# One maximum instruction for two heads' attention scores, over two neighbouring PSUM banks

## Chip, cores and metric

One core of one Trainium2 chip. The metric is the device time of one launch, in microseconds. Engines: PE (matrix products), DVE (vector), ACT (activation functions), POOL, SP (issues the DMAs). Each runs its own queue in order; semaphores order them among each other.

## The reference

A layer over `x` of shape (32, 512, 256), float32. What matters here is the attention, for each of 32 batch elements, 16 heads of 16 features, 512 positions:

```python
scores = jnp.einsum('bthd,bshd->bhts', q, k) * softmax_scale
attention = jax.nn.softmax(scores, axis=-2)
post = jnp.einsum('bhts,bshd->bthd', attention, v)
post = jax.nn.gelu(post, approximate=False) / math.sqrt(S)
```

The softmax runs over t (axis -2), so each row of a score tile with s on the partitions and t on the free axis has its own maximum and sum. Around it: a LayerNorm before, the projections, output projection, residual, LayerNorm, a feed-forward layer (256 to 1024 to 256, gelu), LayerNorm, residual; then a second feed-forward layer with LayerNorm before it and its output scaled by the router's top-2 sum.

## The kernel before

The kernel keeps all weights in SBUF and goes over the 32 elements in a software pipeline. `body(i)` on every engine works on three elements at once: the attention and first dense part of element i (`cur`), the projections of i + 1 (`nxt`), and the second part (lin2, the last LayerNorms, router, second feed-forward layer) of i - 1 (`prv`, `m`). Products are kept exact to float32 by splitting each operand in a high and a low part, so a product is three matmuls.

The attention is 64 tiles, t = 0 to 63, in 16 groups of 4. A tile is 128 keys x 512 queries of one head. Per tile:
- PE: `scores(t)` writes bank t % 4 of four score banks, one matmul (L438). It waits for the exp of tile t - 4, which frees the bank.
- DVE: `find_max(t)` waits for that score and writes the negated row maximum to `negmax` (L766), one instruction per tile.
- ACT: `exp(t)` waits for the maximum, reads the bank, writes `E` (eight slots) and the row sum to `Z` (L643). The first exp of a group also waits until V products have freed the slots of the group before last.

Per group: DVE inverts the four sums (`invert_z`, L770, writes `rZ`) and scales the rows of V (`scale_v`, L782, writes `vpad`). It does so for group g - 1 at t = 4g + 3, ahead of that tile's maximum. PE then adds the V product of group g - 1 (`add_pv`, L450, eight matmuls in the trace) behind score 4g + 5.

The rest of the pipeline is placed by hand into this stretch. `PLACES` gives PE's other work between scores (L417 and L382: slots of lin2, "W2 slots"; L389: transposes; L406: q and k projections into `ql`; L397: V projections; L510: router). ACT evacuates what these leave (L617, L627, L631) behind a given exp, and DVE computes the low parts (`lo_part`, L750, L756, L761) three tiles later. `LN_AT` places the residual adds (L799), the LayerNorm statistics (L726) and aggregates (L733) of `prv` at t = 33 to 51, and `keep_v` (L792) is at t = 60 and 68. POOL splits the input of lin2 in high and low parts (L1001, L1003) in the first half of the stretch, adds a shift (L1029, twice), and normalises from t about 35 on (L949 to L959, then products and sums of 128 x 512, L1018 and L1022), released by the aggregates.

Behind the last V product the dense stretch begins: gelu of the attention, splits, output projection, LayerNorm 1, lin1, and the second feed-forward layer of `prv`.

Of the kernel before, what the change touches and what calls it, by code (L numbers as in the profile page):

```python
# [7 lines left out]
F32 = mybir.dt.float32  # L8
F32R = mybir.dt.float32r
ACT = mybir.ActivationFunctionType  # L10
ALU = mybir.AluOpType
AX = mybir.AxisListType

P = 128
# [10 lines left out]
def build(nc, x, wqk, wv, wo, w1, w2, f1, f2, wr, bqk, bl1, bf1, rows, gb, ident_in, masks_in, out):  # L25
    B, S, D = x.shape
# [8 lines left out]
    T = 4 * G  # L35
# [3 lines left out]
    ctx = ExitStack()  # L39
    with ctx:  # L40
        def sb(name, shape, dt=F32):
            return ctx.enter_context(nc.sbuf_tensor(name, shape, dt))

        def sem(name):
            return ctx.enter_context(nc.semaphore(name))
# [43 lines left out]
        negmax = sb("negmax", [P, T])  # L89
# [17 lines left out]
        rq = sb("rq", [P, CH, 2])  # L107
        wsum = sb("wsum", [P, CH])

        SB = [ctx.enter_context(nc.psum_tensor(f"score{j}", [P, S], F32)) for j in range(4)]  # L110
        PV = ctx.enter_context(nc.psum_tensor("pv", [P, S], F32))
        QL = ctx.enter_context(nc.psum_tensor("ql", [P, S], F32))
        BL = [ctx.enter_context(nc.psum_tensor(f"bl{j}", [P, S], F32)) for j in range(2)]
        FFN1_BANKS = (SB[2], SB[3], QL, PV)
        q_scr = nc.dram_tensor("q_scratch", [2, HALF, 2 * HD, S], F32, kind="Internal").ap()
# [36 lines left out]
        s_max = sem("max_found")  # L152
# [82 lines left out]
        def place_behind(t, lag):  # L235

            for at in range(3):
                gr, rest = divmod(t - lag - (2, 4, 5)[at], 4)
                if rest == 0 and (gr, at) in PLACES:
                    yield PLACES[gr, at]  # L240
# [6 lines left out]
        def stages(i):  # L247

            if not isinstance(i, int):
                return True, True, True  # L250
            return i + 1 < B, 0 <= i < B, i >= 1
# [122 lines left out]
        def _(pe):  # L374
# [9 lines left out]
            def transposes(bank, src):  # L384

                for kt in range(KT):
                    for c in range(2):
                        at = (kt * 2 + c) * P
                        mm = pe.transpose(bank[:, at:at + P], src[:, c, kt * P:(kt + 1) * P], ident[:])  # L389
                return mm  # L390

            def token_major(dst, src, c, w):

                n = 0
                for kt in range(KT):
                    for a, b in HL:
                        mm = pe.matmul(dst, src[:, a, kt, c * P:(c + 1) * P], w[:, b, kt, :], start=(n == 0),  # L397
                                       stop=(n == 3 * KT - 1))
                        n += 1
                return mm  # L400

            def feature_major(dst, src, w, m, kts=range(KT)):

                for kt in kts:
                    for a, b in HL:
                        mm = pe.matmul(dst, w[:, b, kt, m * P:(m + 1) * P], src[:, a, kt, :],  # L406
                                       start=(kt == 0 and (a, b) == HL[0]), stop=(kt == KT - 1 and (a, b) == HL[-1]))
                return mm
# [14 lines left out]
            def body(i):  # L423
# [3 lines left out]
                def scores(t):  # L427
# [8 lines left out]
                    else:  # L436
                        pe.wait_ge(s_exp, T * i + t - 3)
                    pe.matmul(SB[j][:], kst[:, par, j, sc * P:(sc + 1) * P], qst[:, 4 * half + j, :],  # L438
                              start=True, stop=True).then_inc(s_score, 1)
# [115 lines left out]
                def y1_transposes(pr):  # L555
                    pe.wait_ge(s_ya[0], 2 * i + pr + 1)
                    transposes(SB[pr], y1[:, 2 * pr:2 * pr + 2, :]).then_inc(s_yt, 1)

                def lin1(k):
# [4 lines left out]
                    if k >= 4:  # L564
                        pe.wait_ge(s_l1g, 8 * i + k - 3)
                    feature_major(SB[k % 4][:], aT, W1, k).then_inc(s_l1, 1)

# [4 lines left out]
                if cur:  # L572
                    for pr in range(2):
                        for c in range(2):
                            if pr == 0 and c == 0:
                                pe.wait_ge(s_exp, T * (i + 1))
                                pe.wait_ge(s_plo, 2 * (i + 1))
                            mm = token_major(SB[pr][:, c * D:(c + 1) * D], aT, 2 * pr + c, Wo)
                        mm.then_inc(s_op, 1)
# [28 lines left out]
        def _(act):  # L608
            def body(i):
# [23 lines left out]
                def exp(t):  # L633
# [7 lines left out]
                    elif t % 4 == 0:  # L641
                        act.wait_ge(s_pv, G * i + t // 4 - 1)
                    act.activation(E[:, t % ES, :], SB[t % 4][:], ACT.Exp, bias=negmax[:, t:t + 1],  # L643
                                   accum_out=Z[:, t // 4, t % 4:t % 4 + 1]).then_inc(s_exp, 1)
# [49 lines left out]
        def _(dve):  # L694
# [47 lines left out]
            def body(i):  # L742
                nxt, cur, prv = stages(i)
                m = i - 1

                def lo_part(kind, n):

                    if kind == "A" and nxt:
                        dve.wait_ge(s_athi, 2 * (i + 1) + n + 1)
                        dve.tensor_tensor(tT_pair(aT, 1, n), banked(QL), tT_pair(aT, 0, n).bitcast(F32),  # L750
                                          ALU.subtract).then_inc(s_atlo, 1)
                    if kind == "Q" and nxt and n % 2 == 1:
                        job = n // 2
                        tile = (0, 2, 1, 3)[job]
                        dve.wait_ge(s_qkhi, 4 * (i + 1) + job + 1)
                        dve.scalar_tensor_tensor(qkhl[:, job // 2, job % 2, 1, :], QL[:], bqk_c[:, tile:tile + 1],  # L756
                                                 qkhl[:, job // 2, job % 2, 0, :].bitcast(F32), ALU.add,
                                                 ALU.subtract).then_inc(s_qklo, 1)
                    if kind == "N" and prv:
                        dve.wait_ge(s_nthi, 2 * m + n + 1)  # L760
                        dve.tensor_tensor(tT_pair(nT, 1, n), banked(BL[0]), tT_pair(nT, 0, n).bitcast(F32),  # L761
                                          ALU.subtract).then_inc(s_ntlo, 1)

                def find_max(t):
                    dve.wait_ge(s_score, T * i + t + 1)
                    dve.tensor_reduce(negmax[:, t:t + 1], SB[t % 4][:], AX.X, ALU.max, negate=True).then_inc(s_max, 1)  # L766

                def invert_z(gr):
                    dve.wait_ge(s_exp, T * i + 4 * gr + 4)
                    dve.reciprocal(rZ[:, gr % 2, :], Z[:, gr, :]).then_inc(s_rz, 1)  # L770

                def scale_v(gr):

                    half, sc, par, h0 = head_of(gr, 0)
                    if gr >= 2:
                        dve.wait_ge(s_pv, G * i + gr - 1)
                    else:
                        reached(dve, s_pv, G * i + gr - 1)
                    dve.wait_ge(s_rz, G * i + gr + 1)
                    if gr == 0:  # L780
                        dve.wait_ge(s_v, 2 * (i + 1))
                    dve.tensor_tensor(vpad[:, gr % 2, par, :, par * HD:(par + 1) * HD], v[:, sc, h0:h0 + 7:2, :],  # L782
                                      rZ[:, gr % 2, :].unsqueeze(2).to_broadcast([P, 4, HD]),
                                      ALU.mult).then_inc(s_vpad, 1)

                def keep_v(pr):

                    dve.wait_ge(s_vp, 2 * (i + 1) + pr + 1)
                    if cur:
                        dve.wait_ge(s_vpad, G * i + 14 + 2 * pr)  # L790
                    bias = gains[:, 5:6, :].to_broadcast([P, 2, D])
                    dve.tensor_tensor(v[:, 2 * pr:2 * pr + 2, :, :].rearrange("p c h d -> p c (h d)"),  # L792
                                      (BL[1], QL)[pr][:].rearrange("p (c d) -> p c d", c=2), bias,
                                      ALU.add).then_inc(s_v, 1)
# [6 lines left out]
                for t in range(T + TAIL + 4):  # L801
                    if cur and t % 4 == 3 and 7 <= t < T + 4:
                        invert_z(t // 4 - 1)
                        scale_v(t // 4 - 1)
                    if cur and t < T:
                        find_max(t)
                    for place in place_behind(t, 3):
                        lo_part(*place)
                    if nxt and t in (60, 68):
                        keep_v((t - 60) // 8)  # L810
                    if prv and t in LN_AT:
                        step, n, pr = LN_AT[t]
                        if step == "add":
                            add_lin2(pr)
                        if step == "stats":
                            if n == 2:
                                dve.wait_ge(s_r2, 2 * m + pr + 1)
                            else:
                                dve.wait_ge(s_x1, 2 * m + pr + 1)
                            ln_stats(n, (y1, x1)[n - 2], pr)  # L820
                        if step == "aggr":
                            ln_aggr(n, m, pr)
# [286 lines left out]
```

## Time and profile before

| | |
|---|---|
| median of 3 runs | 3476.16 us (3475.63 to 3479.26) |
| the profiled execution | 3475.99 us, its span 3474.2 us |
| mean granted clock of PE | 0.986 |
| PE busy | 3209.4 us (92%) |
| DVE busy | 2682.8 us (77%) |
| ACT busy | 2219.6 us (64%) |
| POOL busy | 1638.7 us (47%) |
| DMA | 29.5% of 16 engines' span, 79 GB/s |

The span runs from the first to the last instruction on the core. Busy shares are averages over the span. A matmul's end is modelled, so the distance of starts tells more on PE than the lengths. The elements in the middle of the run repeat each other to within some hundredths of a microsecond; the rows below are of the sixteenth, whose first score starts 1624.60 us into the span.

### The profile page before, as it was taken

What the parts mean: (1) busy time and instruction counts of PE and PEld (TensorE: products, weight loads), DVE (VectorE), ACT (ScalarE), POOL (GpSimd) and SP (SyncE); (2) the same over time, 40 slices, a digit from 0 to 9 for tenths busy, and PEclk for the clock granted to TensorE, in tenths of its full rate; (3) what the DMA queues carried; (4) which work ended last, traced back from release to release, by engine and by line L of the source; (5) the groups of instructions that cost most, each with busy time, mean ns of one, the idle gap of its engine ahead of it and who ended that gap; (6) DMA issues with size and microseconds to landing.
All of it is one profiled execution on the core that took longest, in us unless ns stands there. A gap on an engine that the chain in (4) does not pass through costs nothing. (4 is left out here: it accounts for less than half of the span.)

```text
span 3474.2 us, 66665 instructions
## 1 busy us (share of the span) xinstructions
PE 3209.4 (92%) x19200; PEld 2260.1 (65%) x19200; DVE 2682.8 (77%) x5811; ACT 2219.6 (64%) x5184; POOL 1638.7 (47%) x2094
## 2 busy tenths in 40 slices
PE   5799999999999999999999999999999999999997
PEld 2566667666667666667666677666676666676656
DVE  5578787778777788877788877787877787777872
ACT  3556766667766667766667666667666677666672
POOL 4344454444454444545444544444544444544443
PEclk9899999999999999999999999999999999999998
DMA  5333322333322333222333223333223333223300
GB/s 161 85 92 86 91 70 58 91 91 85 91 58 67 88 90 85 82 58 79 91 85 91 74 59 85 91 85 91 68 60 91 91 85 89 56 72 86 86 19 19
DMA packets 170655, 276.30 MB, mean 80 GB/s; under 512 B 13668, under 2 KB 62952, under 8 KB 169960
## 3 DMA queue, kind: packets, MB, share of 16 engines
q1 hardware_dynamic: 170472, 274.61, 29.5%
q14 instruction: 159, 1.30, 0.1%
q8 instruction: 24, 0.39, 0.1%
HBM read 173.89 MB, written 100.66 MB: 79 GB/s over the span
## 5 line engine op out<-in xcount | busy, mean ns | idle before, releaser
L766 DVE TENSOR_REDUCE negmax<-score 128x1 f32<-128x512 f32 x2048 | 1328.7, 680 | 392.6 <-PE score L438 388.0
L643 ACT ACTIVATE E<-score,negmax 128x512 f32<-128x512 f32 x2048 | 1391.0, 687 | 285.1 <-DVE negmax L766 179.7
L438 PE MATMUL score<-qst,kst 128*128 128x512 f32 x2048 | 841.6, 445 | 69.4 <-ACT E L643 58.6
L438 PEld LDWEIGHTS score<-qst,kst 128*128 128x128 f32 x2048 | 374.8, 188 | 576.9 <-ACT E L643 417.3
L949 POOL TENSOR_SCALAR veps<-mv 128x2 f32<-128x2 f32 (+1 forms) x224 | 67.6, 302 | 1244.7 <-DVE mv L733 1238.8
L450 PE MATMUL pv<-E,vpad 128*32 128x512 f32 x4096 | 552.8, 612 | 54.4 <-DVE vpad L782 50.5
L417 PE MATMUL bl<-F,hs 128*128 128x256 f32 x3072 | 413.3, 282 | 48.6 <-DVE hs L863 48.6
L417 PE MATMUL bl<-W,hs 128*128 128x256 f32 x3072 | 442.0, 281 | 2.7 <-POOL hs L1003 2.6
L417 PEld LDWEIGHTS bl<-W,hs 128*128 128x128 f32 x3072 | 423.1, 188 | 29.6 <-POOL hs L1003 5.0
L417 PEld LDWEIGHTS bl<-F,hs 128*128 128x128 f32 x3072 | 388.6, 188 | 79.8 <-DVE hs L863 68.8
L643 ACT ACTIVATION_READ_ACCUMULATOR E<-score,negmax 128x1 f32 x2048 | 409.4, 200 | 0.0
L406 PE MATMUL score<-aT,W 128*128 128x512 f32 x1536 | 359.9, 394 | 1.4 <-DVE aT L888 1.4
L1001 POOL TENSOR_SCALAR hs<-g 128x512 fp32r<-128x512 f32 x256 | 159.4, 623 | 413.6 <-PE bl L417 349.5
L1003 POOL TENSOR_TENSOR hs<-g,hs 128x512 fp32r<-128x512 f32 x256 | 329.4, 1287 | 21.4
L406 PEld LDWEIGHTS score<-aT,W 128*128 128x128 f32 x1536 | 288.0, 189 | 63.5 <-DVE aT L888 1.8
L684 ACT ACTIVATE g<-score,bl_c 128x512 f32<-128x512 f32 x256 | 176.6, 690 | 200.7 <-PE score L406 200.7
L863 DVE TENSOR_TENSOR hs<-g,hs 128x512 fp32r<-128x512 f32 x256 | 259.7, 1014 | 8.8
L406 PE MATMUL ql<-aT,Wqk 128*128 128x512 f32 x768 | 229.3, 408 | 19.7 <-DVE qkhl L756 18.3
L861 DVE CAST hs<-g 128x512 fp32r<-128x512 f32 x256 | 159.3, 622 | 106.5 <-PE bl L417 84.1
L782 DVE TENSOR_TENSOR vpad<-v,rZ 128x64 f32<-128x64 f32 x512 | 212.7, 415 | 24.6
L406 PE MATMUL score<-nT,F 128*128 128x512 f32 x768 | 207.1, 414 | 0.0
L450 PEld LDWEIGHTS pv<-E,vpad 128*32 128x32 f32 x4096 | 80.8, 108 | 192.4 <-DVE vpad L782 139.0
(106 smaller groups left out, 4114.6 us busy)
## 6 DMA issues: line engine op xcount, KB each, us to landing
qst<-q_scratch SPq DMA_DIRECT2D x256, 256.0 KB, 5.2
kst<-k_scratch SPq DMA_DIRECT2D x256, 256.0 KB, 4.1
k_scratch<-qkhl SPq DMA_DIRECT2D x192, 256.0 KB
q_scratch<-qkhl SPq DMA_DIRECT2D x128, 256.0 KB
xa<-in_x SPq DMA_DIRECT2D x32, 512.0 KB, 3.4
x<-in_x SPq DMA_DIRECT2D x32, 512.0 KB, 3.3
out<-x SPq DMA_DIRECT2D x64, 256.0 KB, 2.2
E<-in_f SPq DMA_DIRECT2D x2, 1024.0 KB, 9.0
```

Source lines behind the costliest of these rows:

```text
L406: mm = pe.matmul(dst, w[:, b, kt, m * P:(m + 1) * P], src[:, a, kt, :], start=(kt == 0 and (a, b) == HL[0]), stop=(kt == KT - 1 and (a, b) ...
L417: mm = pe.matmul(dst, hs[:, k % 2, a, at], w[:, b, k, :], start=(k == 0 and c == 0 and (a, b) == HL[0]), stop=False, skip_group_check=True)
L438: pe.matmul(SB[j][:], kst[:, par, j, sc * P:(sc + 1) * P], qst[:, 4 * half + j, :], start=True, stop=True).then_inc(s_score, 1)
L450: mm = pe.matmul(PV[32 * j:32 * j + 32, :], vpad[:, gr % 2, par, j, :], E[:, (4 * gr + j) % ES, :], start=(gr % 8 == 0), stop=(gr % 8 == 7))
L643: act.activation(E[:, t % ES, :], SB[t % 4][:], ACT.Exp, bias=negmax[:, t:t + 1], accum_out=Z[:, t // 4, t % 4:t % 4 + 1]).then_inc(s_exp, 1)
L684: act.activation(g[:, k, :], SB[k % 4][:], ACT.Gelu, bias=bl1_c[:, k:k + 1]).then_inc(s_l1g, 1)
L766: dve.tensor_reduce(negmax[:, t:t + 1], SB[t % 4][:], AX.X, ALU.max, negate=True).then_inc(s_max, 1)
L782: dve.tensor_tensor(vpad[:, gr % 2, par, :, par * HD:(par + 1) * HD], v[:, sc, h0:h0 + 7:2, :], rZ[:, gr % 2, :].unsqueeze(2).to_broadcast ...
L861: dve.tensor_copy(hs[:, k % 2, 0, :], g[:, k, :]).then_inc(s_n2hi, 1)
L863: dve.tensor_tensor(hs[:, k % 2, 1, :], g[:, k, :], hs[:, k % 2, 0, :].bitcast(F32), ALU.subtract).then_inc(s_n2lo, 1)
L1001: pool.tensor_scalar(hs[:, k % 2, 0, :], g[:, k, :], 1.0, 0.0, ALU.mult, ALU.add).then_inc(s_f2hi, 1)
L1003: pool.tensor_tensor(hs[:, k % 2, 1, :], g[:, k, :], hs[:, k % 2, 0, :].bitcast(F32), ALU.subtract).then_inc(s_f2lo, 1)
```

## The change

The four score banks become two PSUM tensors of two banks each. `find_max` runs for odd t only: it waits for score t (and with it score t - 1, which is ahead of it on PE), and one `tensor_reduce` over [128, 2, 512] writes two columns of `negmax`. It adds 2 to the semaphore that exp waits on. The instruction stands where the maximum of the odd tile stood, so behind the Z inversion and V scaling at t = 4g + 3, and behind the low parts and statistics placed at the even tile before it. PE, ACT, POOL and SP keep their instructions and order.

```diff
-        SB = [ctx.enter_context(nc.psum_tensor(f"score{j}", [P, S], F32)) for j in range(4)]
+
+        SBP = [ctx.enter_context(nc.psum_tensor(f"score{j}", [P, 2, S], F32)) for j in range(2)]
+        SB = [SBP[j // 2][:, j % 2, :] for j in range(4)]
...
                 def find_max(t):
+
                     dve.wait_ge(s_score, T * i + t + 1)
-                    dve.tensor_reduce(negmax[:, t:t + 1], SB[t % 4][:], AX.X, ALU.max, negate=True).then_inc(s_max, 1)
+                    dve.tensor_reduce(negmax[:, t - 1:t + 1], SBP[t // 2 % 2][:], AX.X, ALU.max,
+                                      negate=True).then_inc(s_max, 2)
...
-                    if cur and t < T:
+                    if cur and t < T and t % 2 == 1:
                         find_max(t)
```

## Rows read from the trace of the kernel before

**Rows 1.** The page, parts 1 and 2: busy time, and granted clock in 40 slices.
```profile
PE 3209.4 (92%) x19200; PEld 2260.1 (65%) x19200; DVE 2682.8 (77%) x5811; ACT 2219.6 (64%) x5184; POOL 1638.7 (47%) x2094
...
PEclk9899999999999999999999999999999999999998
```
**Rows 2.** Busy time by stretch: stretch and its length, then each engine (instructions), clock, DMA.
```profile
1624.60:1687.20 62.60, 58.57 (x355) 35.33 (x354) 56.97 (x121) 52.70 (x139) 28.13 (x38) 1.00 0.33 91
1687.20:1729.60 42.40, 40.51 (x249) 34.69 (x249) 26.89 (x60) 16.64 (x25) 22.37 (x27) 1.00 0.25 65
```
**Rows 3.** Busy time by stretch, the two halves: PE, PEld, DVE, ACT, POOL in order.
```profile
1632.30:1653.00 20.70, 20.70 (x147) 13.85 (x140) 18.16 (x37) 17.19 (x48) 10.14 (x10) 1.00 0.11 25
1655.00:1686.00 31.00, 27.24 (x155) 14.62 (x149) 30.59 (x72) 26.14 (x68) 14.22 (x24) 1.00 0.50 142
```
**Rows 4.** Groups by line: DVE, out<-in, count, busy us, mean ns, idle before.
```profile
L766 DVE TENSOR_REDUCE negmax<-score 128x1 f32<-128x512 f32 x2048 | 1328.7, 680 | 392.6 <-PE score L438 388.0
...
L827 DVE TENSOR_REDUCE rl<-bl 128x32 f32<-128x64 f32 x32 | 7.1, 222 | 4.8 <-PE bl L510 4.6
...
L716 DVE TENSOR_TENSOR Wqk<-x,Wqk 128x1024 fp32r<-128x1024 f32 x1 | 1.2, 1219 | 0.0
```
**Rows 5.** Timeline, tiles 0 to 10: start, length, instruction, count, [idle before <-releaser].
```profile
1627.19 0.69 ACT L643 ACTIVATE E<-score,negmax 128x512 f32<-128x512 f32 x1
...
1629.05 0.81 PE L438 MATMUL score<-qst,kst 128*128 128x512 f32 x2
...
1629.48 1.29 DVE L766 TENSOR_REDUCE negmax<-score 128x1 f32<-128x512 f32 x2 [0.23 <-PE score L438]
...
1629.86 0.70 ACT L643 ACTIVATE E<-score,negmax 128x512 f32<-128x512 f32 x1
...
1631.37 0.50 PE L438 MATMUL score<-qst,kst 128*128 128x512 f32 x1 [0.17 <-ACT E L643]
1631.58 2.47 DVE L766 TENSOR_REDUCE negmax<-score 128x1 f32<-128x512 f32 x4
```
**Rows 6.** Timeline of PE: scores of t = 21, 24 and 25.
```profile
1642.90 0.40 PE L438 MATMUL score<-qst,kst 128*128 128x512 f32 x1
...
1645.50 0.39 PE L438 MATMUL score<-qst,kst 128*128 128x512 f32 x1
...
1646.44 0.39 PE L438 MATMUL score<-qst,kst 128*128 128x512 f32 x1
```
**Rows 7.** Timeline, group 5: POOL's two additions, and DVE's V scaling.
```profile
1647.79 2.55 POOL L1029 TENSOR_TENSOR x<-x,gains 128x512 f32<-128x512 f32 x2
...
1649.10 1.32 DVE L782 TENSOR_TENSOR vpad<-v,rZ 128x64 f32<-128x64 f32 x1
```
**Rows 8.** Timeline, dense stretch: a DVE cast beside two POOL instructions in a row.
```profile
1703.24 1.29 POOL L992 TENSOR_TENSOR y<-y,gains 128x512 f32<-128x512 f32 x1
1703.38 1.43 DVE L861 CAST hs<-g 128x512 fp32r<-128x512 f32 x1
...
1704.49 2.57 POOL L1053 TENSOR_TENSOR ares<-xa,gains 128x1024 f32<-128x1024 f32 x1
```
**Rows 9.** Timeline, group 8: aggregates, POOL's product behind them, DVE's V scaling.
```profile
1658.15 0.24 DVE L733 BATCH_NORM_AGGREGATE mv<-stats 128x2 f32<-128x6 f32 x2
...
1661.33 1.28 POOL L1018 TENSOR_TENSOR y<-y,gains 128x512 f32<-128x512 f32 x1
...
1661.53 1.15 DVE L782 TENSOR_TENSOR vpad<-v,rZ 128x64 f32<-128x64 f32 x1
```
**Rows 10.** Timeline, end of the attention: maxima 62 and 63, last scaling, last V product.
```profile
1684.88 0.68 DVE L766 TENSOR_REDUCE negmax<-score 128x1 f32<-128x512 f32 x1
...
1685.83 0.68 DVE L766 TENSOR_REDUCE negmax<-score 128x1 f32<-128x512 f32 x1
...
1687.57 0.23 DVE L782 TENSOR_TENSOR vpad<-v,rZ 128x64 f32<-128x64 f32 x1
...
1688.39 1.06 PE L450 MATMUL pv<-E,vpad 128*32 128x512 f32 x8
```

## The prediction

> **What bounds the kernel now.** I read the page first: over the span PE is busy 92% and no other engine over 77%, at a granted clock of 1.0 in nearly all slices (the 2.4 GHz level) [rows 1]. So I asked which stretches PE does not fill. One batch element takes 105.0 us: 62.6 us of attention over 64 score tiles (t = 0 to 63), then 42.4 us of dense work [rows 2]. In the dense work PE is busy 40.5 of 42.4 us, and the change touches nothing there. The attention stretch has two halves [rows 3]. In the first (t about 8 to 29) PE is busy 20.7 of 20.7 us, DVE 18.2, ACT 17.2. In the second (t about 34 to 62) DVE is busy 30.6 of 31.0 us and PE 27.2: there the maxima share DVE with LayerNorm statistics, the low parts of the splits and residual adds. So DVE's length counts in the second half, and in the first only the delay from a score to its exp. That is what the change trades.
>
> **Price of the new instruction.** One maximum over 512 takes 680 ns; the reduction over 64 columns of a bank takes 222 ns [rows 4]. The slope is 458 / 448 = 1.02 ns a column, so 1024 columns take 680 + 523 = 1203 ns. The 1024-wide subtraction takes 1219 ns [rows 4]. I take 1.21 us. Bounds: 1.20 us, and 1.29 us, which two single maxima in a row take now [rows 5] (nothing merged inside the instruction). In a run of them four take 2.47 us [rows 5], so one occupies DVE for (2.47 - 0.68) / 3 = 0.60 us and a pair 2 x 0.60 = 1.20 us; the new one occupies 1.21 - 0.08 (the same overlap) = 1.13 us. Gain: **0.07 us a pair**, about 1.0 us over the 15 pairs of the second half, and nothing in the first half, where DVE has slack. The count of semaphore steps stays, and exp (wait on t + 1) is released for both tiles at once. PE and POOL get no new instruction.
>
> The Trainium skill speaks on both sides (Perfetto Trace Analysis, Optimizing Scalar/DVE Operations): grouping into larger operations can help if the engine is saturated, and where Vector is not saturated but makes bubbles elsewhere, breaking instructions up may get work done sooner. By the first sentence alone the element would be about 1 us shorter, by the second it would be longer from its first half. The trace has one half of each kind.
>
> **Price of the delay.** Now a tile's max starts 0.04 us after its own score and its exp 0.03 us after the max. With pairs the even tile waits for the odd one's score and for 1.21 us instead of 0.68. Nothing stands behind the wait on DVE that could have used the time, except on odd t the Z inversion and the V scaling, which now stand ahead of both maxima. I went through one element (the one that starts at 1624.60) tile by tile, with the lengths of its rows, the queue order of the code and the four banks (score t waits for exp t-4). The places where it bends:
>
> 1. *Fill.* exp 0 to 3 start where they do now: they queue behind the table load and their maxima are long done [rows 5]. Tiles 4 and 5 are different. Score 5 starts at 1629.05 and ends at 1629.44, because a W2 slot stands between scores 4 and 5. Now exp 4 starts at 1629.86. With the pair the max runs 1629.48 to 1630.69 and exp 4 starts at 1630.72, 0.86 later. Score 8 waits for exp 4 and score 9 for exp 5, and PE has nothing else in between; score 9 already starts behind a gap that ACT ended [rows 5]. With exp 4 ending at 1631.41 and exp 5 at 1632.08, score 9 starts at 1632.22 instead of 1631.37. So PE is **0.85 us later**, in a half in which it has nothing to win it back.
> 2. *First half, steady.* The longest ring is: score 4g+1, pair max, exp 4g, score 4g+4, a W2 slot, score 4g+5. It takes 0.39 + 0.04 + 1.21 + 0.03 + 0.69 + 0.14 + 0.94 (the distance of the two scores) = 3.44 us, where PE needs 3.54 us for a group (1642.90 to 1646.44) [rows 6]. It just fits: I add 0.05 us in all. Its cover is PE's own work; where PE has less work for a group, the ring shows.
> 3. *vpad behind POOL, group 5.* DVE's product of two SBUF operands (vpad) does not run beside POOL's: issued at 1649.10, just behind the start of POOL's second addition, it ends at 1650.42, 0.08 us after that one [rows 7]. In the new order it is issued about 0.8 us earlier against POOL, in the first of POOL's two additions. A DVE cast in that place ended 0.28 us behind POOL's first product, though the next had been started [rows 8]. So vpad slips in between them, the pair max behind it ends at about 1651.3 instead of 1651.0, and little changes. If it had to wait for the second addition too: 1.2 us more.
> 4. *Into the second half.* The max of t = 32, 33 ends 1.48 us later than now: 0.95 by the late PE and 0.53 by the pair's length. From here DVE has no gaps, and what it saves counts: with two pairs (0.14) and the small gaps that it has now at t = 33 and 34 (0.2), 1.14 us are left at t = 37.
> 5. *vpad behind POOL, group 8.* Now vpad is issued at 1661.53, 0.20 us behind the start of POOL's gain product, and takes 1.15 us instead of 0.23 [rows 9]. POOL's product starts 2.94 us after the end of the aggregates (1658.39) that release its LayerNorm [rows 9]. In the new order DVE has, from there to vpad: a low part 0.66, a pair 1.13, a residual add 0.60, rZ 0.20, less overlap about 2.5 us. So vpad is issued 0.4 us ahead of the product, and **0.92 us are won**: the lag shrinks to 0.1 us, and stays within 0.1 us of now up to t = 55.
> 6. *End.* From t = 55 the other work on DVE thins out, the ring of point 2 with its longer max is the limit, and the lag grows to 0.4 us. The last two exps start only after the pair: now the max of t = 62 is done at 1685.56 and that of 63 at 1686.51 [rows 10], so exp 62 loses its head start of 0.6 us. The last exp ends 1.0 us later. Part of this is hidden: the last V product waits on PE behind router matmuls until 1688.39, 0.6 us after its vpad [rows 10]. But those move too, since score 63 comes 1.1 us later. I get **+0.8 us** for the last V product, behind which the whole dense work starts.
>
> **Sum.** +0.85 + 0.10 + 0.53 (fill, ring, the longer pair where DVE closes up) - 0.34 - 0.92 - 0.10 (savings, the avoided stall) + 0.3 (ring near the end) + 0.6 (the last pair) - 0.2 (hidden behind the router) = +0.8 us an element, and 32 x 0.8 = 26 us. The profiled execution took 3475.99 us (1.8 us of it outside the span of 3474.2); the median of the runs is 0.2 us above. Forecast 3476.2 + 25.6 = **3502 us**.
>
> **Rivals.** (a) *A re-phased wait behind POOL*: the 0.4 us of point 5 is small; if vpad of group 8 or 10 still lands behind POOL's product, or that of group 5 waits for both additions, 0.9 to 1.2 us an element come on top: 3476 + 32 x 1.75 = 3532 us. Against it: in each of these places one row shows the order that I assume. (b) *Faster, because DVE is the bound in the second half*: every delay of the first half is absorbed by slack that I do not see, and DVE's saving and the avoided stall reach the end. It would then be -0.5 to -1.0 us an element (half to all of the 15 x 0.07 us, or more with the stall): about 3476 - 32 x 0.65 = 3455 us. It decides from the point where PE's 0.85 us of the fill are hidden. Against it: PE has no idle time at all in 20.7 us [rows 3]. For it: the first half hands over to a DVE that is already full, so what PE loses is partly covered. (c) *No change*: the late pair at the end hides wholly behind the router matmuls, or the stalls won are two instead of one: 3476 us. A pair of 1.29 us instead of 1.21 (no merging) adds 0.08 x about 20 pairs = up to 1.6 us an element and lands near (a).
> The Trainium skill (GPSIMD Engine Reference, Specifications) says that POOL's SBUF interface is shared with DVE instructions with two SBUF inputs; the rows of points 3 and 5 agree, and the maxima, which read PSUM, are not held in any row there.
>
> **How the numbers follow.** Forecast 0.50, (a) 0.22, (b) 0.14, (c) 0.14. The measurement tells some 0.2% (7 us, 0.22 us an element) from no change. Slower 0.50 + 0.22 = 0.72, same 0.14, faster 0.14. The range leaves out the outer half of (a)'s spread above and of (b)'s below: 3462 to 3545 us. The likeliest case alone, with 0.3 to 1.3 us an element, is 3485 to 3518 us.
>
> **What would show it.** Right: 1024 maxima of 1.21 us; exp 4 of each element starts 3.5 us after exp 0 instead of 2.7; PE idle ahead of score 8 with ACT as releaser; vpad of group 8 at 0.23 us; the element longer by 0.8 us, all in attention, the dense stretch at 42.4 us. Wrong: a pair over 1.3 us; PE closing the 0.85 us before t = 30; a vpad of over 1 us in groups 8 to 10 (then a); or an attention stretch under 62.6 us (then b).

## The result and the profile after

| | before | after |
|---|---|---|
| median | 3475.89 us | 3579.96 us |
| span of the profiled execution | 3474.2 us | 3579.3 us |
| one element, mean of 8 from the sixteenth on | 105.04 us | 108.38 us |
| attention stretch of the sixteenth, first score to last exp | 62.63 us | 65.86 us |

The ratio is 1.030 (95% interval 1.028 to 1.032): 104 us slower. The direction was forecast, the size was not: 26 us were predicted, and 3580 lies outside the range of 3462 to 3545.

The page of the kernel after, parts 1 and 5, against [rows 1, 4]:

```profile
PE 3243.8 (91%) x19200; PEld 2249.5 (63%) x19200; DVE 2621.1 (73%) x4787; ACT 2211.5 (62%) x5184; POOL 1644.3 (46%) x2094
...
L769 DVE TENSOR_REDUCE negmax<-score 128x2 f32<-128x1024 f32 x1024 | 1245.7, 1219 | 547.6 <-PE score L440 531.1
L645 ACT ACTIVATE E<-score,negmax 128x512 f32<-128x512 f32 x2048 | 1390.5, 686 | 397.7 <-DVE negmax L769 378.8
```

The instruction does what it says: 1024 of 1.219 us instead of 2048 of 0.680 us, and DVE is 62 us less busy. But DVE's idle time ahead of the maxima rose from 393 [rows 4] to 548 us. Busy time by stretch, the sixteenth element, against [rows 2]:

```profile
1672.20:1738.10 65.90, 60.59 (x360) 35.78 (x359) 54.60 (x89) 52.51 (x139) 28.18 (x38) 1.00 0.31 87
1738.10:1780.60 42.50, 39.85 (x244) 34.09 (x244) 27.14 (x60) 16.57 (x24) 22.56 (x27) 1.00 0.24 64
```

In these two stretches the granted clock is 1.00 in both kernels (the 2.4 GHz level). The attention stretch takes 65.9 us instead of 62.6 with 2.4 us less DVE work in it; the dense stretch is 0.1 us longer.

Over the whole span the clock is not the same: it is 0.986 before and 0.989 after. In nine of the thirty elements between the first and the last of the kernel before, it falls to the 1.2 GHz level for 3.4 us (6.8 us in two of them), some 64 us behind the element's first score. One of them, in the twenty-second element:

```profile
2318.60:2322.00 3.40, 3.40 (x13) 1.80 (x6) 0.99 (x6) 2.60 (x4) 0.00 (x0) 0.50 1.09 211
```

An element with such a fall lasts 105.5 us (107 us with the longer one) instead of 104.98, which is 7.9 us over the thirty. So the elements of the kernel before do not all repeat each other to within hundredths of a microsecond. In the kernel after, none of the thirty has a fall. At the full clock the element is 3.40 us longer (108.38 against 104.98), and the change loses some 8 us less than its longer elements would cost.

The waits over the whole span (who, for whom, us in total, times, longest), first before, then after:

```profile
PEld score L438 <- ACT E L643: 417.3, 635, 1.3
DVE negmax L766 <- PE score L438: 388.0, 252, 12.4
...
ACT E L643 <- DVE negmax L766: 179.7, 405, 11.5
...
ACT E L643 <- PE pv L450: 98.5, 162, 1.1
```
```profile
PEld score L440 <- ACT E L645: 716.5, 999, 2.2
DVE negmax L769 <- PE score L440: 531.1, 343, 11.7
...
ACT E L645 <- DVE negmax L769: 378.8, 645, 13.4
...
PE score L440 <- ACT E L645: 167.2, 393, 1.4
```

Three waits grew together: exp for the maximum, the next score for the exp, the maximum for the score. That is one ring, and it went from a ring with slack to the thing that is late. Before, exp often waited for the V product instead (98.5 us; after, 3.1).

**Where in the element.** The table takes each event's time from the element's own first score, and subtracts the same of before, in us. The last column is the prediction's.

| event | lag | predicted |
|---|---|---|
| score 9 (fill) | +1.79 | +0.85 |
| score 33 | +2.34 | +0.95 |
| max of t = 33 | +2.95 | +1.48 |
| max of t = 37 | +2.75 | +1.14 |
| max of t = 39 (V scaling of group 8) | +1.97 | +0.2 |
| max of t = 51 | +1.88 | about +0.1 |
| max of t = 61 | +2.58 | +0.4 |
| last exp | +3.24 | +1.0 |
| next element's first score | +3.43 | +0.8 |

The fill, in the timeline of the kernel after, against [rows 5]:

```profile
1672.92 2.35 DVE L769 TENSOR_REDUCE negmax<-score 128x2 f32<-128x1024 f32 x2 [8.79 <-PE score L440]
...
1674.32 1.28 ACT L645 ACT_TABLE_LOAD   x1 [1.24 <-DVE negmax L769]
...
1677.99 1.22 DVE L769 TENSOR_REDUCE negmax<-score 128x2 f32<-128x1024 f32 x1 [2.72 <-PE score L440]
...
1679.25 0.69 ACT L645 ACTIVATE E<-score,negmax 128x512 f32<-128x512 f32 x1 [0.84 <-DVE negmax L769]
...
1680.08 0.49 PE L440 MATMUL score<-qst,kst 128*128 128x512 f32 x1 [0.87 <-ACT E L645]
```

The Exp table is not loaded ahead of the wait but behind it: ACT sits idle for 1.24 us until the first pair's maximum is there (before, 0.41 us, ended by the first single maximum), and only then loads for 1.28 us. The same load in the kernel before:

```profile
1625.90 1.28 ACT L643 ACT_TABLE_LOAD   x1 [0.41 <-DVE negmax L766]
```

The difference is 0.83 us that the prediction did not have, ahead of the 0.86 us that it had.

The ring in the first half, t = 12 to 17:

```profile
1684.82 0.40 PE L440 MATMUL score<-qst,kst 128*128 128x512 f32 x1
...
1685.33 1.22 DVE L769 TENSOR_REDUCE negmax<-score 128x2 f32<-128x1024 f32 x1
...
1686.66 0.69 ACT L645 ACTIVATE E<-score,negmax 128x512 f32<-128x512 f32 x1 [0.50 <-DVE negmax L769]
...
1687.49 0.50 PE L440 MATMUL score<-qst,kst 128*128 128x512 f32 x1
...
1688.52 0.40 PE L440 MATMUL score<-qst,kst 128*128 128x512 f32 x1
```

From score 13 to score 17 it is 3.70 us: score 0.40, start of the max 0.11 later, 1.22, exp 0.11 later, 0.69, score 16 after 0.14, and 1.03 to score 17. PE needs 3.54 [rows 6]. The prediction had 3.44.

Group 8, aggregates, V scaling and POOL's product, against [rows 9]:

```profile
1708.55 0.24 DVE L735 BATCH_NORM_AGGREGATE mv<-stats 128x2 f32<-128x6 f32 x2
...
1711.27 0.45 DVE L786 TENSOR_TENSOR vpad<-v,rZ 128x64 f32<-128x64 f32 x1
...
1711.73 1.29 POOL L1022 TENSOR_TENSOR y<-y,gains 128x512 f32<-128x512 f32 x1
```

vpad is issued 0.46 us ahead of POOL's product, as forecast (0.4), and takes 0.45 us instead of 1.15.

### The profile page after: what moved, and what is told of

The parts are those of the page before. It is cut to its first block and busy times, and to the rows that moved or that the text cites. A ratio compares the mean times of both kernels' runs of the same rounds, so it can differ in the third digit from the quotient of the medians.

```text
span 3579.3 us, 65769 instructions
## 1 busy us (share of the span) xinstructions
PE 3243.8 (91%) x19200; PEld 2249.5 (63%) x19200; DVE 2621.1 (73%) x4787; ACT 2211.5 (62%) x5184; POOL 1644.3 (46%) x2094
## 5 line engine op out<-in xcount | busy, mean ns | idle before, releaser
L769 DVE TENSOR_REDUCE negmax<-score 128x2 f32<-128x1024 f32 x1024 | 1245.7, 1219 | 547.6 <-PE score L440 531.1
L440 PE MATMUL score<-qst,kst 128*128 128x512 f32 x2048 | 902.3, 461 | 180.0 <-ACT E L645 167.2
L867 DVE TENSOR_TENSOR hs<-g,hs 128x512 fp32r<-128x512 f32 x256 | 280.6, 1096 | 8.8
L408 PE MATMUL ql<-aT,Wqk 128*128 128x512 f32 x768 | 221.9, 398 | 5.4 <-DVE qkhl L758 4.0
L408 PE MATMUL score<-nT,F 128*128 128x512 f32 x768 | 198.6, 401 | 0.0
L963 POOL TENSOR_SCALAR y<-y,negmean,rstd 128x256 f32<-128x256 f32 x256 | 181.7, 717 | 27.8 <-POOL rstd L958 27.8
L958 POOL TENSOR_TENSOR rstd<-veps,half_c 128x2 f32<-128x2 f32 x256 | 180.3, 709 | 18.6
```

The lines of the kernel that those rows point to most:

```text
L769: dve.tensor_reduce(negmax[:, t - 1:t + 1], SBP[t // 2 % 2][:], AX.X, ALU.max, negate=True).then_inc(s_max, 2)
L867: dve.tensor_tensor(hs[:, k % 2, 1, :], g[:, k, :], hs[:, k % 2, 0, :].bitcast(F32), ALU.subtract).then_inc(s_n2lo, 1)
L958: pool.tensor_tensor(rstd[:, n, c:c + 2], veps[:, n, c:c + 2], half_c[:], ALU.pow).then_inc(s_rs[n], 1)
L963: pool.tensor_scalar(dst, src, negmean[:, n, c:c + 1], rstd[:, n, c:c + 1], ALU.add, ALU.mult).then_inc(s_nm[n], 1)
```

## The experiments

Theory A: the loss is the delay from a score to its exp, mostly the even tile's, where PE or the table load waits for it. Rival B: the merged instruction itself costs. Rival C: the order, maxima behind the Z inversion and V scaling. Rival D: grouping pays where DVE is saturated. Further rivals stand in the expectations. The ratios are to the kernel before, with 95% intervals. All kernels compute the whole layer.

**1 and 2. The table load.** In the kernels after and before:

```diff
+        warm = sb("warm", [P, 1])
...
+                if cur:
+                    act.activation(warm[:], half_c[:, 0:1], ACT.Exp)
                 for t in range(T + TAIL):
                     if cur and t < T:
                         exp(t)
```

> The changed kernel, with one small Exp activation (128 x 1, into a tile that nobody reads) put ahead of exp 0 of each element, so that the Exp table is loaded without waiting for a maximum. Theory A (delay from score to exp): in the changed kernel the table load waits for the first pair's maximum and starts 0.83 us later than before the change; PE is full in the first half and cannot win it back. So it gives back 0.8 us an element, 3580 - 27 = 3553 us. Rival B (the merged instruction itself is what costs, by a longer start and a longer hold of two banks; the start of an element is hidden): within 5 us of 3580.

> The kernel before, with the same small Exp activation ahead of exp 0. Its table load waits 0.41 us behind the last gelu, and the small activation takes some 0.2 us. Theory A: up to 0.2 us an element is won, 3470 us (between 3463 and 3476). Rival B: no change, 3476 us. It also tells how much of e1 is not owed to the pair.

Measured: 3555.51 us, 1.023 (1.021 to 1.024), and 3472.53 us, 0.9992 (0.998 to 1.000). The timeline of the first:

```profile
1659.58 2.36 DVE L772 TENSOR_REDUCE negmax<-score 128x2 f32<-128x1024 f32 x2 [8.79 <-PE score L441]
1659.76 1.28 ACT L650 ACT_TABLE_LOAD   x1
...
1661.16 0.67 ACT L646 ACTIVATE E<-score,negmax 128x512 f32<-128x512 f32 x1
```

The load now runs beside the maximum. The changed kernel gets 24 us back (27 forecast). The kernel before gets 4 us, which the interval does not tell from nothing (its elements at the full clock last 104.83 us instead of 104.98). A quarter of the loss is the table load, and it is hidden nowhere.

**3 and 4. Two maxima in the pair's place.** e3 (one wait, two single instructions), and e4 (each with its own wait):

```diff
                     dve.wait_ge(s_score, T * i + t + 1)
-                    dve.tensor_reduce(negmax[:, t - 1:t + 1], SBP[t // 2 % 2][:], AX.X, ALU.max,
-                                      negate=True).then_inc(s_max, 2)
+                    for u in (t - 1, t):
+                        dve.tensor_reduce(negmax[:, u:u + 1], SB[u % 4], AX.X, ALU.max, negate=True).then_inc(s_max, 1)
```
```diff
-                    dve.wait_ge(s_score, T * i + t + 1)
...
+                    for u in (t - 1, t):
+                        dve.wait_ge(s_score, T * i + u + 1)
+                        dve.tensor_reduce(negmax[:, u:u + 1], SB[u % 4], AX.X, ALU.max, negate=True).then_inc(s_max, 1)
```

> The changed kernel with two single maxima in the place of the one pair: same wait for the odd tile's score, same place in DVE's queue, but each tile's maximum is announced when it is done, so the even exp starts 0.53 us earlier. Theory A: the even exp is what the ring and the table load wait for, and most of the loss goes: table load 0.3 us late instead of 0.83, ring 3.70 - 0.53 = 3.17 us against PE's 3.54. 3485 to 3505 us. Rival B: the same or better, 3476 to 3490. Rival C (the order: Z inversion and V scaling now stand ahead of the even tile's maximum at t = 4g + 3): most of the loss stays, over 3540 us.

> As e3, but the even tile's maximum waits for its own score only: what is left of the change is that the even maximum stands behind what the code places between even and odd tile (low parts, statistics, at t = 4g + 3 the Z inversion and V scaling). Theory A: near the kernel before, 3470 to 3490 us; the difference to e3 is the wait for the odd score. Rival C: over 3540 us.

Measured: 3486.77 us, 1.003 (1.002 to 1.004), and 3450.83 us, **0.992** (0.991 to 0.994). The timeline of e3, the fill:

```profile
1626.33 2.48 DVE L770 TENSOR_REDUCE negmax<-score 128x1 f32<-128x512 f32 x4 [8.72 <-PE score L440]
...
1627.20 1.28 ACT L645 ACT_TABLE_LOAD   x1 [0.63 <-DVE negmax L770]
...
1630.79 1.29 DVE L770 TENSOR_REDUCE negmax<-score 128x1 f32<-128x512 f32 x2 [1.97 <-PE score L440]
...
1631.51 0.69 ACT L645 ACTIVATE E<-score,negmax 128x512 f32<-128x512 f32 x1 [0.23 <-DVE negmax L770]
```

The even exp starts 0.72 us after its max did, while the odd one's still runs. In e3 the lag is +0.56 us at score 12 and still +0.56 at score 29, where the changed kernel goes from +1.79 to +2.47: with the even tile released at 0.68 us nothing builds up. So the change comes apart in three pieces, each a difference of two neighbouring kernels:

- order alone (e4 - before): **-26 us**
- both maxima wait for the odd score (e3 - e4): **+36 us**
- one instruction for two, so that the even exp waits for both (after - e3): **+93 us**

Of the 26 us of the order some 8 are the clock: none of e4's thirty elements in the middle has a fall, and at the full clock its element is 0.53 us shorter than before (104.45 against 104.98), 17 us over 32. Neither e3 nor the kernel after has a fall there either, so the other two pieces hold none of it.

C falls: the order is a gain. (It costs 0.30 us at score 10, of which 0.06 are left at the maximum of t = 37.) B as stated falls in part: the piece that costs is the merging, but by when it announces the even tile, not by its length (1.22 us against 1.28 for two). Where the pair waits for the odd score, its start is 0.11 us behind the score's end (the median over the whole run). A single one's is 0.04, also in e3, where the first of the two waits for the same odd score; so the 0.07 us belongs to the instruction and not to the wait, and is B's only trace. e4 was better than theory A had it by 20 us, and why was the next question.

**5. One maximum moved in the kernel before.**

```diff
-                    if cur and t < T:
+                    if cur and t == 39:
+                        find_max(38)
+                    if cur and t < T and t != 38:
                         find_max(t)
```

> The kernel before with one maximum moved: that of t = 38 stands behind the Z inversion and V scaling of t = 39 instead of ahead of them. It tests whether what the changed order wins is the one V scaling of group 8 that waits 0.9 us behind POOL's product. Theory A: in e4 the lag at the maximum of t = 39 drops by 0.77 us in one step; moved alone it should give the same: 3476 - 32 x 0.75 = 3452 us. Rival E (e4's gain is spread over all groups, by an earlier V scaling): about 1/15 of 26 us, so 3474 us.

Measured: 3446.28 us, **0.9915** (0.990 to 0.993). The timeline, against [rows 9]:

```profile
1644.34 0.39 DVE L782 TENSOR_TENSOR vpad<-v,rZ 128x64 f32<-128x64 f32 x1
...
1644.74 1.29 POOL L1020 TENSOR_TENSOR y<-y,gains 128x512 f32<-128x512 f32 x1
```

One V scaling that is issued 0.40 us ahead of POOL's product instead of 0.20 us behind it is worth 0.77 us at the maximum of t = 39, and all of it reaches the next element (-0.75 us at the full clock). That is 24 us; the trace has 6 us more from the clock, which falls in three of e5's thirty elements and in nine of the kernel before. 28 us from one line: in e4 the lag at t = 39 drops by the same 0.77 us, and it is a part of the change that the prediction had right.

**6. No pairs in the fill.** The changed kernel, with single maxima for t < 8:

```diff
+                        if t >= 8:
+                            if t % 2 == 1:
+                                find_two(t)
+                        else:
+                            find_max(t)
```

> The changed kernel with single maxima in their old places for t = 0 to 7, pairs from t = 8 on. Takes the fill away. Theory A: score 12 of an element is 1.79 us late in the changed kernel and would be on time; the rest of the pairs costs what it did: 3580 - 32 x 1.75 = 3524 us. Rival F (the length of the element is set by the rings later on, and what the fill loses is only waited for elsewhere): over 3560 us.

Measured: 3521.08 us, 1.013 (1.011 to 1.015). 59 us of the 104 are the fill, the 24 us of the table load among them. The rest of the build-up is seen by itself here: score 12 +0.01, score 17 +0.34, score 21 +0.32, score 25 +0.62, score 29 +0.80 us.

**7 and 8. Pairs only where DVE has no gaps.** The same edit with the condition `34 <= t < 62`; e8 has in addition, for the other tiles, the two maxima of e4 at odd t.

> Single maxima in their old places for t < 34 and t > 61, pairs for t = 34 to 61, where DVE has no gaps. It tests the saving by itself, where it should count. Rival D (grouping pays where the engine is saturated): 14 x 0.07 us of saving and 0.8 us by the V scaling of group 8 that no longer waits: 3476 - 32 x 1.8 = 3420 us. Theory A (delay eats the saving even there): in the changed kernel the second half won only 0.39 us against its start, 0.8 of which is that V scaling, so the pairs lose 0.4 us: 3464 us (3450 to 3476).

> As e4 (two single maxima at odd t, each with its own wait), but pairs for t = 34 to 61. To be held against e4 (3451 us), it tells what merging is worth in the saturated half alone, the order being the same. Theory A: worse than e4 by 0.3 to 0.5 us an element, 3460 to 3467 us. Rival D: better by 14 x 0.07 us an element, 3420 us.

Measured: 3463.79 us, 0.997 (0.996 to 0.998), and 3468.67 us, 0.998 (0.997 to 0.999). D falls for the stretch as a whole: e8 is 18 us slower than e4, and e7 17 us slower than e5. But the lags say that D is right in a part of it. In e7, against before:

| max of t = | 35 | 37 | 39 | 43 | 47 | 51 | 55 | 59 | 63 |
|---|---|---|---|---|---|---|---|---|---|
| e7 | -0.13 | -0.19 | -0.97 | -1.06 | -1.09 | -1.09 | -0.83 | -0.32 | -0.39 |
| e9 (next) | -0.14 | -0.20 | -0.97 | -1.06 | -1.07 | -1.11 | -1.10 | -1.10 | -1.10 |

Up to t = 47 the seven pairs win 0.3 us together, 0.04 us a pair (and 0.77 more at t = 39, the avoided wait); e8 against e4, with the same order, wins 0.25 us there. That is less than the 0.06 us by which a pair occupies DVE for a shorter time (1.14 us from its start to that of the instruction right behind it, against 2 x 0.60). From t = 51 on the ring takes 0.8 us back. DVE's share of busy time does not tell the two parts from each other: in the kernel before it is busy 17.46 of 17.60 us at t = 35 to 50 and 11.26 of 11.40 us from t = 51 on.

**9 and 10. Pairs for t = 34 to 49,** and the same with the early table load.

> Pairs for t = 34 to 49 only, single maxima in their old places elsewhere. In e7 the lag against the kernel before is -1.09 us at the maximum of t = 47 to 51 and -0.39 us at that of t = 63. Theory A: a pair's 0.07 us counts only where DVE has no gaps (t = 34 to 49), and its delay costs from t = 50 on: without pairs there, -1.0 us an element stays to the end: 3476 - 32 x 1.0 = 3443 us, 3 us under e5, which has no pair at all. Rival G (the second half gives back whatever was won, by other waits): 3455 us or more.

> e9 with the small Exp activation of e1 and e2 ahead of exp 0. e2 showed -0.07 us an element. Theory A: 2 us under e9, 3441 us.

Measured: 3447.04 us, 0.9915 (0.990 to 0.993), and **3440.83 us**, 0.9898 (0.988 to 0.991), the fastest kernel here. The lag stays at -1.10 us to the end, so within an element theory A holds. Yet e9 is not faster than e5, although its mean element is 0.2 us shorter (104.07 against 104.29 us). The first element, in which there is no second part of an earlier one to fill DVE, lasts 96.2 us in e9 and 94.3 in e5, so pairs cost 1.8 us there. The rest is the clock. e9's elements come in two lengths, 103.9 and 104.4 us, and the long ones are exactly those in which the granted clock falls to the 1.2 GHz level for 3.4 us, 62 to 63 us behind the element's first score. The same place in the sixteenth and the seventeenth element of e9 (stretch and its length, then PE, PEld, DVE, ACT, POOL, clock, DMA):

```profile
1670.40:1673.80 3.40, 3.40 (x21) 2.20 (x21) 1.20 (x7) 1.95 (x3) 0.00 (x0) 1.00 1.06 214
1774.44:1777.86 3.42, 3.42 (x13) 1.55 (x14) 1.13 (x7) 2.01 (x3) 0.00 (x0) 0.51 1.09 218
```

Twelve of e9's thirty elements in the middle have a fall (one of them of 6.8 us) and lose 8.0 us by it, against three and 1.8 us in e5; all four executions of e9 have a mean clock of 0.983, those of e5 0.989 or 0.990. At the full clock e9's element is 103.89 us and e5's 104.23: the 0.3 us that theory A had, 10 us over thirty elements. The clock takes 6 of them, the first element 1.8, and the last, with a further fall of 6.8 us, 2.3. Ahead of the fall PE did the same in both elements of the rows above (a wait of 0.33 us for the last V scaling but one, a V product, router matmuls); why the clock falls in the one and not in the other stays open.

e10 is 6 us under e9 and not the 2 forecast. By the traces 4 of them are its elements at the full clock (103.75 us, 0.14 us less each), 1.3 the first element and 1.6 fewer falls of the clock.

**11 and 12. Scores side by side.** On PE, in the kernels after and before:

```diff
-                        if j == 1 and cur and gr >= 1:
-                            add_pv(gr - 1)
-                        at = (0, None, 1, 2)[j]
-                        if (gr, at) in PLACES:
+                        at = (None, 0, 1, 2)[j]
+                        if at == 0 and (gr, at) in PLACES:
+                            other(*PLACES[gr, at])
+                        if j == 1 and cur and gr >= 1:
+                            add_pv(gr - 1)
+                        if at != 0 and (gr, at) in PLACES:
                             other(*PLACES[gr, at])
```

> The changed kernel with one edit on PE: score 4g + 5 stands directly behind score 4g + 4, and the other work that stood between them comes behind both. It takes 0.7 us out of the ring score 4g + 5, pair maximum, exp, score, score, and leaves PE's work the same: 0.40 + 0.10 + 1.22 + 0.11 + 0.67 + 0.69 + 0.14 = 3.33 us instead of 3.70, under PE's 3.54 us a group. Theory A: the 0.5 us that build up between t = 12 and 32, part of the fill (0.3) and of the ring near the end go: 3545 to 3565 us. Rival H (the ring is not what binds, the exps or DVE's order are): within 8 us of 3580.

> The same edit in the kernel before, as the control of e11: its ring is far under PE's need (0.39 + 0.04 + 0.68 + 0.03 + 0.69 + 0.14, then the slot), so nothing is won, and PE may wait for exp 4g + 1 where it worked before. Theory A: 3476 to 3490 us. Rival H: no bound.

Measured: 3597.93 us, 1.035 (1.033 to 1.037), and 3516.82 us, 1.012 (1.010 to 1.013). e11 went the other way than forecast, and the control lost 41 us where at most 14 were expected. The timeline of e12:

```profile
1658.15 0.69 ACT L645 ACTIVATE E<-score,negmax 128x512 f32<-128x512 f32 x1 [0.92 <-PE pv L450]
...
1658.83 0.68 ACT L645 ACTIVATE E<-score,negmax 128x512 f32<-128x512 f32 x1
```

With the slot behind both scores the V product is later, and the first exp of a group waits for it because it frees the E slots. That makes a second ring: exp 4g 0.07 us behind the V product, the odd exp's end after 0.67 + 0.69, score after 0.14, then score 0.23, slot 0.70, V product 1.06: 3.56 us, just over PE's 3.54. The ring is named by this and not sized: score 17 is 0.26 us later against the kernel before than score 13 was, score 21 and 25 another 0.12 and 0.13. So the edit takes one ring away and closes another, and e11 does not measure what it was made for. Against its own control the pair costs 81 us (3598 - 3517) instead of 104, which fits with a part of the ring being gone and does not prove it.

## Why the prediction was wrong

Wrong in size, by its own steps, in us an element:

- **Price of the instruction** (1.21 us, 0.07 us a pair): right in length, 1.219 us measured. Of the 0.07 us a pair, 0.04 reached the lag at t = 34 to 47 (e7, e9).
- **Point 1, fill, is the step that failed first.** It said that exp 0 to 3 "start where they do now: they queue behind the table load and their maxima are long done". The load itself waits for the first maximum. +0.83 went missing; e1 gives 24 us of it back. The part that it had, 0.86, came out as 0.96. Measured in all +1.79.
- **Point 2, first-half ring, is the second.** "It just fits": 3.44 us against 3.54. Measured 3.70. (The text of point 2 adds 0.05 us for the ring, the sum 0.10; neither changes the outcome.) Missing were 0.07 us at the start of the max (0.11 behind the score, not 0.04), 0.08 at the first exp of a group (0.11 behind the max, not 0.03), and 0.09 between the two scores (1.03, not 0.94) once PE stands idle ahead of the first. Each was read off one row of a kernel in which that ring did not bind; the 0.11 at the first exp of a group stands in the kernel before as well, at t = 40 in 28 of 32 elements. Up to score 33 this gave +0.55 instead of +0.10.
- **Point 3**: right. vpad of group 5 slipped in between POOL's two additions (0.69 us long, 1.32 before), and there is no step in the lag there.
- **Point 4**: +0.61 for the pair's length (0.53 forecast), then -0.20 to t = 37 (0.34 forecast).
- **Point 5**: right. -0.78 (0.92 forecast); e5 shows it alone, -0.77.
- **Point 6, end, is the third.** The ring near the end took +0.69 from t = 51 on, not +0.3 from 55; the last pair +0.67 (0.6 forecast); and nothing was hidden behind the router: +0.2 came on top where 0.2 was to be taken off.

Sum measured: 1.79 + 0.55 + 0.61 - 0.20 - 0.78 - 0.09 + 0.69 + 0.67 + 0.2 = 3.44, times 32 is 110 us, against 104 measured. The spans of the two traces differ by 105 us: +7.1 in the first element, +91.7 in the thirty behind it, +6.4 from the last element's first score on. Thirty times 3.40 would be 102; the kernel before loses 7.9 us of that to the clock, which the sum does not have, and the second and the thirty-first element grow by 2.1 us each and not by 3.4. The first element grows more: its attention stretch from 55.3 to 63.5 us (first score to last exp), because PE has no slots of an earlier element to fill the ring with. That is what point 2 said of its cover ("where PE has less work for a group, the ring shows"), but the sum took 32 equal elements.

Rival (a), a wait behind POOL, did not happen. Rival (b), faster, did not come about; only the order, moved alone (e5), is faster, by 28 us. The two sentences of the Trainium skill (Perfetto Trace Analysis, Optimizing Scalar/DVE Operations) each hold in a stretch of this case: grouping won 0.04 us a pair at t = 34 to 47, and cost 59 us in the fill, where DVE was idle for 2.7 us ahead of the pair. A busy DVE was not enough, though: from t = 51 on, with DVE as busy, grouping lost 0.8 us (e7).

## What to carry over

Merging two instructions saves 0.07 us of length here and delays the first consumer by the length of the second. Price the delay as a ring, with every hand-over as it is when the ring binds, and ask of each wait what else stands behind it on that engine, a table load included. And take a change apart: this one held a gain of some 26 us in its order, under 130 us of loss. When two kernels differ by a few microseconds, look at the clock of each element before you look for a wait.

## What the runs showed of the hardware

- A table load stands behind the semaphore wait of the activation that needs it: ACT idle 1.24 us, then 1.28 us of load. A 128 x 1 activation ahead of the wait (0.20 us) moves the load beside the wait.
- One reduction over two neighbouring PSUM banks takes 1.219 us, two in a row over one bank each 1.28 to 1.29 us. It starts 0.11 us behind the matmul's end, a single one 0.04.
- A DVE product of two SBUF operands (0.22 us when free) issued 0.20 us behind the start of POOL's took 1.15 us; issued 0.40 us ahead of it, 0.39 us.
- The granted clock of PE fell to the 1.2 GHz level for 3.4 us, some 63 us into an element, in nine of thirty elements of the kernel before, three of e5's, twelve of e9's and none of the changed kernel's. Each such fall made the element 0.5 us longer; what decides in which elements it comes is not shown.
